# Work ahead for the next pair in another order (contexts, rows, keys, queries, values), and turned inputs in three PSUM banks

## The chip, the cores and the metric

The kernel runs on one core of a Trainium2 chip. The metric is the time of one execution on the device in microseconds (us), lower is better.

## What is computed

The input `x` has 8 batches of 128 rows of 512 numbers. Four stages follow each other, each added to `x` with a gate:

```python
x = x + tanh(g_xattn[0]) * autocorrelation(layernorm(x), ctx, ctx)            # FFT correlation, top 9 delays
x = x + tanh(g_ffn[0])   * (layernorm(x) @ (W + low rank).T + bias)           # feed-forward
x = x + tanh(g_xattn[1]) * attention(layernorm(x), ctx, ctx, w_q, w_k, w_v, w_out, mask)
x = x + tanh(g_ffn[1])   * experts(layernorm(x), A, B, Wr)                    # top 16 of 64 experts, rank 16
```

The change lies in the third stage and in what runs into it from the second. There, 32 query heads of 16 numbers share 8 key and value heads; a batch's queries come from its normalised rows, its keys and values from its context (`ctx`, 128 rows of 512).

## The kernel before, in words

The program is written out per engine: TensorE (PE), VectorE (DVE), ScalarE (ACT), GpSimd (POOL) and the DMA queue of SyncE (SP). Each engine runs its own list in order, and semaphores make one wait for another. All products keep fp32 accuracy by splitting a factor into a rounded part ("high", made by ScalarE) and the rest ("low", made by VectorE, `low`, line 719), and multiplying three times (`mm3`).

Stage three works on pairs of batches, called pair 0 to 3 here; `u` is 0 or 1 inside a pair. Before a pair can be scored, its *work ahead* must be done: both contexts turned (`("c", 0)`, `("c", 1)`), both batches' normalised rows turned (`("x", 0)`, `("x", 1)`), the queries (`("q", 0)`, `("q", 1)`: half of the heads each, for both batches), the keys (`("k", 0)`, for both batches) and the values. Turning is a transpose on TensorE into a PSUM bank, after which ScalarE writes the high part and VectorE the low part. In the kernel before, the values of batch `u = 0` are computed in the same item as the keys (`ahead_mm`, item "k"), those of `u = 1` in an item `("v", 1)`.

Queries and keys lie in SBUF with 16 numbers of a head on partitions, and the score products want them stacked otherwise. So `stack` (SP, line 339) sends `qp` (1 MB) out to `q_turn` in DRAM and `kp` (512 KB) to `k_turn`, and loads them back with other strides: per batch three DMAs of 256 KB into `qst` (line 356) and three of 128 KB into `kst` (line 361). A batch's tiles can be loaded only when the pair before has finished its scores from them (`after_group`, a wait on `less_mm`).

For pair 0 the work ahead is spread over the feed-forward of batches 2 to 5 by the table `FIRST`. For pairs 1 to 3 it runs inside the loop over the pairs (`attention(i, True)`, three rounds), by the table `AHEAD`: 16 steps `s`, one for each batch of the pair and key head. In a step TensorE computes the scores less the maxima, then the attended values of two steps before (`attend`), and then the item that `AHEAD` has for that step. `AHEAD_BANK` and `FIRST_BANK` say in which of the PSUM banks an item is made: `INPUT_BANK` (bank 2), `RING` (banks 0 and 1) or `LESS_RING` (3 and 4).

```python
AHEAD = {1: ("c", 0), 3: ("x", 0), 4: ("c", 1), 5: ("x", 1), 7: ("q", 0), 9: ("q", 1), 11: ("k", 0), 13: ("v", 1)}
```

After step 15 TensorE goes on to the next pair: `scores_for_max` (eight groups, each one matmul of the mask and two of `kst` by `qst`) waits at its first group for all six loads of that batch (`stacked[u]`), and at its second for the values (`v_set`). VectorE takes each group's row maxima (line 972); they are turned, split and sent by four small DMAs into `qst` (line 370).

Meanwhile GpSimd loads and splits the experts' weights (`split`, lines 448 to 456) in 1 MB pieces, from 155.8 us on until pair 1 is done.

Of the kernel before, what the change touches and what calls it, by code (L numbers as in the profile page):

```python
# [80 lines left out]
def flamingo_kernel(nc, x, ctx_in, mask, mask_t, gates, w_base, lora_a, lora_b, lora_w, bias, wq, wk, wv, wo,  # L81
                    moe_a, moe_b, w_router, mats, parity, out):
    with ExitStack() as st:
# [162 lines left out]
        staged += [(moe_b[:, c:c + 4, :], MB[:, :, c:c + 4, :], 3, 2.0) for c in range(0, KC, 4)]  # L246


        FIRST = {2: (("c", 0), ("c", 1)), 3: (("x", 0), ("x", 1), ("k", 0)), 4: (("q", 0), ("q", 1)), 5: (("v", 1),)}

        DELAYED_BANK, EVEN_BANK, ODD_BANK = 0, 1, 2
        CORR_BANK = 4, 3
# [10 lines left out]
        def max_bank(u, n):  # L263

            if u == 0 or n < MAX_FIRST:
# [4 lines left out]
        MAX_STEPS = 0, 1  # L270
        MAX_TURN = 3

        AHEAD = {1: ("c", 0), 3: ("x", 0), 4: ("c", 1), 5: ("x", 1), 7: ("q", 0), 9: ("q", 1), 11: ("k", 0), 13: ("v", 1)}
        AHEAD_BANK = {("x", 0): INPUT_BANK, ("x", 1): INPUT_BANK, ("c", 0): INPUT_BANK, ("c", 1): INPUT_BANK,
                      ("q", 0): RING[0], ("q", 1): RING[1], ("k", 0): INPUT_BANK, ("v", 1): RING[1]}
        FIRST_BANK = {**AHEAD_BANK, ("c", 1): RING[1], ("x", 0): RING[0], ("x", 1): LESS_RING[0]}

        def input_bank(pair, item, n):

# [9 lines left out]
        @block.sync  # L289
        def _(sp):  # L290

            for u in (0, 1):
                for p in range(4):
                    sp.sem_inc(x_new[p][u], 1)
            def rows_in(b):
                sp.dma_start(X[:, b, :], x[b]).then_inc(x_in[b], 16)

            def context_in(b):
                if b >= 2:
                    sp.wait_ge(half_mm, b - 1)  # L300
                sp.dma_start(ctx_s[:, b % 2, :], ctx_in[b % B]).then_inc(ctx_ld[b % 2], 16)

            def both_halves(b):
                v = b % SETS
                sp.wait_ge(cyc_out, 2 * b + 2)
                sp.dma_start(B1s[v][HALF + 1:S], B1s[v][1:HALF]).then_inc(cyc_twice[b % 2], 16)
                sp.dma_start(B2s[v][1:HALF], B2s[v][HALF + 1:S]).then_inc(cyc_twice[b % 2], 16)
                sp.dma_start(B2s[v][0:1], ctx_in[b, S - 1:S]).then_inc(cyc_twice[b % 2], 16)
                sp.wait_ge(half_out, 2 * b + 2)
                sp.dma_start(C1s[v][HALF:S], C1s[v][0:HALF]).then_inc(half_twice[b % 2], 16)  # L310
                sp.dma_start(C2s[v][0:HALF], C2s[v][HALF:S]).then_inc(half_twice[b % 2], 16)

            sp.dma_start(M[:, 0:2, :], mats[:, 0:2, :]).then_inc(mats_in, 16)
            context_in(0)
            rows_in(0)
            rows_in(1)
            context_in(1)
            sp.dma_start(M[:, 2:, :], mats[:, 2:, :]).then_inc(rest_in, 16)
            rows_in(2)
            both_halves(0)  # L320
            context_in(2)
            rows_in(3)
            both_halves(1)
            context_in(3)
            rows_in(4)
            rows_in(5)
            both_halves(2)
            context_in(4)
            rows_in(6)
            rows_in(7)  # L330
            for tile, src in (W0, w_base), (LA, lora_a), (LB, lora_b), (lw[:, 0:1], lora_w), (BI, bias):
                sp.dma_start(tile[:], src).then_inc(lora_in, 16)
            for tile, src in (mask_u8[:, 0, :], mask), (mask_u8[:, 1, :], mask_t), (par[:], parity):
                sp.dma_start(tile, src).then_inc(mask_in, 16)
            for b in range(LEAD, B):
                both_halves(b)
                context_in(b + 2)

            def stack(pair, after_group):

                def keys_away():
                    sp.wait_ge(k_low, pair + 1)
                    sp.dma_start(k_turn, kp[:].rearrange("p w u e n -> p w u (e n)").bitcast(F32)).then_inc(k_away, 16)

                if not after_group:
                    keys_away()
                sp.wait_ge(q_low, 2 * pair + 2)
                sp.dma_start(q_turn, qp[:].rearrange("p w u j n -> p w u (j n)").bitcast(F32)).then_inc(q_away, 16)
                if after_group:
                    keys_away()  # L350
                sp.wait_ge(q_away, 16 * pair + 16)
                for u in (0, 1):
                    if after_group:
                        after_group(u)
                    for slot, part in enumerate(SLOTS[0]):
                        sp.dma_start(qst[32 * slot:32 * slot + 32, u, :, :].bitcast(F32),
                                     q_turn.rearrange("(r p) w u n -> w u p r n", p=32)[part, u]).then_inc(stacked[u], 16)
                    if u == 0:
                        sp.wait_ge(k_away, 16 * pair + 16)
                    for slot, part in enumerate(SLOTS[1]):  # L360
                        sp.dma_start(kst[32 * slot:32 * slot + 32, u, :, :, :].rearrange("p r e n -> p r (e n)").bitcast(F32),
                                     k_turn.rearrange("(r p) w u n -> w u p r n", p=32)[part, u]).then_inc(stacked[u], 16)

            def maxima(i, u):

                sp.wait_ge(mT_low, 2 * i + u + 1)
                for e in (0, 1):
                    for part in (0, 1):
                        row = TOP_ROW + 2 * e + part
                        sp.dma_start(qst[row:row + 1, u, :, :].rearrange("p r (j n) -> p (r j) n", j=HPG).bitcast(F32),  # L370
                                     mT[16 * e:16 * e + 16, u, part, :].bitcast(F32)).then_inc(maxima_in[u], 16)

            stack(0, None)
            maxima(0, 0)
            with sp.Fori(0, PAIRS - 1) as i:
                for u in (0, 1):
                    sp.wait_ge(cT_mm[u], i + 1)
                    sp.dma_start(ctx_s[:, u, :], ctx_in[2 * i + u + 2]).then_inc(ctx_ld[u], 16)
                maxima(i, 1)

                stack(i + 1, lambda u: sp.wait_ge(less_mm, STEPS * i + GROUPS * (u + 1)))
                maxima(i + 1, 0)
            maxima(PAIRS - 1, 1)
            with sp.Fori(0, PAIRS) as i:
                for u in (0, 1):
                    sp.wait_ge(x_new[3][u], i + 2)
                    sp.dma_start(out[2 * i + u], X[:, 2 * i + u, :]).then_inc(stored, 16)
            sp.wait_ge(stored, 16 * B)
# [311 lines left out]
        def _(dve):  # L700
# [16 lines left out]
            def low(dst, whole, high):  # L717

                return v.tensor_tensor(dst, whole, high.bitcast(F32), ALU.subtract)  # L719
# [143 lines left out]
            def ahead_low(pair, item, n):  # L863
# [7 lines left out]
                elif item == "q":  # L871
                    dve.wait_ge(q_high, 4 * pair + 2 * n + 2)
                    js = slice(2 * n, 2 * n + 2)
                    for u in (0, 1):
                        last = low(qp[:, 1, u, js, :], o.rearrange("p (j u n) -> p j u n", j=2, u=2)[:, :, u, :],
                                   qp[:, 0, u, js, :])
                    last.then_inc(q_low, 1)
                elif item == "k":
                    dve.wait_ge(k_mm, pair + 1)
                    for e in (0, 1):  # L880
                        v.tensor_scalar(kf[:, :, e, :], o[:, 0:2 * S].rearrange("p (u n) -> p u n", u=2), par[:, e:e + 1], None,
                                        ALU.mult).then_inc(k_set, 1)
                    values(pair, 0)
                    dve.wait_ge(k_high, pair + 1)
                    low(kp[:, 1, :, :, :], kf[:], kp[:, 0, :, :, :]).then_inc(k_low, 1)

            def values(pair, u):
                dve.wait_ge(v_mm, 2 * pair + u + 1)
                v.tensor_copy(vx[:, u, :, 0:DH], bank[:, AHEAD_BANK["kv"[u], u], (2 + u) * S:(3 + u) * S]
                              .rearrange("p (g w) -> p g w", w=DH)).then_inc(v_set, 1)  # L890

            for u in (0, 1):
# [168 lines left out]
        def _(pe):  # L1061
# [133 lines left out]
            def ahead_mm(pair, item, n, after_maxima=None):  # L1195
# [6 lines left out]
                    transposes(o, xn[:, n, :]).then_inc(xT_mm[2], 1)  # L1202
                elif item == "c":
                    pe.wait_ge(ctx_ld[n], 16 * pair + 16 * PAIRS + 16)
                    if after_maxima is not None and n == 1:
                        pe.wait_ge(xT_low[2], 2 * pair + 1)
                    elif after_maxima is not None:
                        pe.wait_ge(mT_low, after_maxima)
                    transposes(o, ctx_s[:, n, :]).then_inc(cT_mm[n], 1)
                elif item == "q":  # L1210
# [8 lines left out]
                    last.then_inc(q_mm, 1)  # L1219
                elif item == "k":  # L1220
                    pe.wait_ge(cT_low, 2 * pair + 2)
                    values_mm(o, 0)
                    for c in range(C):
                        last = mm3(o[:, 0:2 * S], [WK[:, w, c, :] for w in (0, 1)], [cT[:, c, w, :, :] for w in (0, 1)],
                                   c == 0, c == C - 1)
                    last.then_inc(k_mm, 1)
                elif item == "v":
                    pe.wait_ge(q_low, 2 * pair + 2)
                    values_mm(o, 1)

            def values_mm(o, u):
                for c in range(C):
# [225 lines left out]
```

## Time and profile before

| | us |
|---|---|
| three runs | 477.77, 480.5, 481.44 (median 480.5) |
| the profiled execution | 477.64 |
| its span in the trace | 475.8 |
| busy in it: TensorE / VectorE / ScalarE / GpSimd | 424.3 / 268.5 / 135.2 / 119.3 |

The span runs from the first instruction of the trace to the last; some 1.8 us lie around it. Of the span, roughly 0 to 118 us belong to the first stage, 118 to 157 us to the feed-forward with pair 0's work ahead, 157 to 361 us to the attention, and the rest to the experts. A row of a timeline gives the start, the duration, the engine, the line, the operation, and in brackets how long the engine had been idle and what ended that. TensorE's busy time counts matmuls that overlap, so it reads high; waits are read better from the brackets.

### The profile page before, as it was taken

What the parts mean: (1) busy time and instruction counts of PE and PEld (TensorE: products, weight loads), DVE (VectorE), ACT (ScalarE), POOL (GpSimd) and SP (SyncE); (2) the same over time, 40 slices, a digit from 0 to 9 for tenths busy, and PEclk for the clock granted to TensorE, in tenths of its full rate; (3) what the DMA queues carried; (4) which work ended last, traced back from release to release, by engine and by line L of the source; (5) the groups of instructions that cost most, each with busy time, mean ns of one, the idle gap of its engine ahead of it and who ended that gap; (6) DMA issues with size and microseconds to landing.
All of it is one profiled execution on the core that took longest, in us unless ns stands there. A gap on an engine that the chain in (4) does not pass through costs nothing.

```text
span 475.8 us, 6880 instructions
## 1 busy us (share of the span) xinstructions
PE 424.3 (89%) x2352; PEld 334.3 (70%) x2352; DVE 268.5 (56%) x818; ACT 135.2 (28%) x274; POOL 119.3 (25%) x133
## 2 busy tenths in 40 slices
PE   6679999969998679977899979998999999999996
PEld 2445545425797559965799759996897788888884
DVE  2579999996874642335623383137515655555542
ACT  3445455422432024310333105220431111111110
POOL 2645553662862255644000000000100000000000
PEclk9979999998999889998999999999999999999999
DMA  5893222100016632484103910264000000000001
GB/s 200 254 366 111 79 68 80 34 0 1 1 45 178 148 118 83 176 230 102 47 3 128 202 48 3 88 160 85 5 1 0 1 23 22 22 14 8 23 22 44
DMA packets 18966, 38.37 MB, mean 81 GB/s; under 512 B 3305, under 2 KB 7145, under 8 KB 17537
## 3 DMA queue, kind: packets, MB, share of 16 engines
q1 hardware_dynamic: 17584, 31.09, 23.2%
q0 software_dynamic: 1072, 6.95, 4.3%
q8 instruction: 11, 0.18, 0.1%
q10 hardware_dynamic: 288, 0.07, 0.1%
q14 instruction: 11, 0.08, 0.1%
HBM read 25.29 MB, written 8.39 MB: 71 GB/s over the span
## 4 chain that ended last, share of the span: by engine, by line
PE 55%; DVE 23%; DMA 10%; issue 5%; ACT 3%; SPq 2%; POOL 1%; DVEq 0%
PE bank L1065 51%; DMA kst<-k_turn 5%; PE bank L1075 4%; DVE mx L972 3%; DMA k_turn<-kp 2%; DVE less L767 2%; DVE delay_terms L797 2%; DVE less L752 2%; DVE wts L780 1%; DVE xT L719 1%; DVE expc L772 1%; DVE delay_terms L789 1%; DVE top L759 1%; DVE top L748 1%; ACT xT L512 1%
## 5 line engine op out<-in xcount | busy, mean ns | idle before, releaser
L1065 PEld LDWEIGHTS bank<-vx,ET 128*128 128x128 f32 x512 | 66.1, 192 | 3.9
L1065 PE MATMUL bank<-never,ident_bf 128*128 128x512 bf16 x128 | 52.1, 407 | 16.7 <-DMA kst<-k_turn 9.9
L1065 PE MATMUL bank<-vx,ET 128*128 128x119 f32 x512 | 65.8, 272 | 0.0
L655 ACT ACTIVATE ET<-bank 128x512 f32<-128x512 f32 x64 | 38.1, 597 | 65.7 <-PE bank L1065 65.7
L401 POOL TENSOR_TENSOR var_eps<-mv,eps 128x1 f32 x8 | 1.5, 190 | 215.1 <-DVE mv L715 215.1
L972 DVE TENSOR_REDUCE mx<-bank 128x4 f32<-128x512 f32 x64 | 40.7, 686 | 14.4 <-PE bank L1065 13.8
L1065 PE MATMUL bank<-MB,qst 128*128 128x512 f32 x192 | 45.7, 393 | 1.0 <-DVE qst L719 1.0
L1065 PE MATMUL bank<-MA,xT 128*128 128x512 f32 x192 | 45.7, 393 | 0.0
L1065 PEld LDWEIGHTS bank<-MB,qst 128*128 128x128 f32 x192 | 35.5, 188 | 8.4 <-DVE qst L719 1.2
L1065 PEld LDWEIGHTS bank<-MA,xT 128*128 128x128 f32 x192 | 35.5, 188 | 7.2
L1065 PE MATMUL bank<-qst,kst 100*128 100x512 f32 x64 | 38.1, 597 | 0.0
L512 ACT ACTIVATE xT<-bank 128x512 fp32r<-128x512 f32 x32 | 18.7, 596 | 67.4 <-PE bank L1075 67.4
L1065 PE MATMUL bank<-kst,qst 96*128 96x256 f32 x128 | 36.3, 406 | 0.0
L1065 PEld LDWEIGHTS bank<-never,ident_bf 128*128 128x128 bf16 x128 | 13.0, 102 | 26.8 <-issue 11.9
L719 DVE TENSOR_TENSOR xT<-bank,xT 128x512 fp32r<-128x512 f32 x32 | 21.7, 683 | 16.7 <-ACT xT L512 16.7
L1065 PE MATMUL bank<-delay_terms,M 128*128 128x512 f32 x64 | 28.9, 594 | 0.8 <-DVE delay_terms L789 0.8
L1065 PEld LDWEIGHTS bank<-kst,qst 96*128 96x128 f32 x128 | 27.7, 217 | 2.3
L1065 PE MATMUL bank<-WO,xT 128*128 128x512 f32 x96 | 25.1, 405 | 1.5 <-DVE xT L719 1.5
L1036 DVE TENSOR_TENSOR X<-bank,X 128x512 f32 (+1 forms) x8 | 5.5, 692 | 35.6 <-PE bank L1065 35.6
L1065 PE MATMUL bank<-W0p,xT 128*128 128x512 f32 x96 | 25.3, 415 | 0.0
L512 ACT ACTIVATE spectra<-bank 64x512 f32<-64x512 f32 (+1 forms) x32 | 19.0, 593 | 20.1 <-DVE delay_terms L789 10.2
L1065 PE MATMUL bank<-xT,WQ 128*128 128x256 f32 x192 | 24.6, 285 | 0.0
(139 smaller groups left out, 711.3 us busy)
## 6 DMA issues: line engine op xcount, KB each, us to landing
qst<-q_turn SPq DMA_DIRECT2D x24, 256.0 KB, 5.7
ctx_s<-in_ctx SPq DMA_DIRECT2D x16, 256.0 KB, 2.9
q_turn<-qp SPq DMA_DIRECT2D x4, 1024.0 KB, 3.9
kst<-k_turn SPq DMA_DIRECT2D x24, 128.0 KB, 5.6
X<-in_x SPq DMA_DIRECT2D x8, 256.0 KB, 3.8
spectra<-spectra SPq DMA_DIRECT2D x16, 128.0 KB, 2.4
k_turn<-kp SPq DMA_DIRECT2D x4, 512.0 KB, 2.9
raw<-in_moe_a POOLq DMA_DIRECT2D x2, 1024.0 KB, 5.9
```

The source lines that it names most:

```text
L512: return a.activation(dst, src, ACT.Copy)
L655: a.activation(ET[:, s % 4, :, :], bank[:, LESS_RING[s % 2], :], ACT.Exp, scale=DH ** -0.5).then_inc(probs, 1)
L719: return v.tensor_tensor(dst, whole, high.bitcast(F32), ALU.subtract)
L748: v.max(top16[:, u, c, 0:8], corr[:, c, :]).then_inc(picked, 1)
L752: v.match_replace(less[:, 0, c, 0:S], top16[:, u, c, 0:8], corr[:, c, :], TAKEN).then_inc(less8, 1)
L759: v.max(top16[:, u, c, 8:16], less[:, 0, c, 0:S]).then_inc(picked, 1)
L767: v.match_replace(less[:, 1, c, :], top16[:, u, c, 8:16], less[:, 0, c, :], TAKEN).then_inc(picked, 1)
L797: v.tensor_tensor(delay_terms[:, 2 + n, :], bank[:, ODD_BANK, :], Cs[b % SETS], ALU.mult).then_inc(odd_prod, 1)
L972: v.reduce_max(mx[:, u, :, r, 2 * half:2 * half + 2].rearrange("p e j -> p j e"), max_bank(u, n).rearrange("p (j e s) -> p j e s", j=2, e= ...
L1036: v.tensor_tensor(X[:, b, :], bank[:, 4 * u + 2, :], X[:, b, :], ALU.add).then_inc(x_new[3][u], 1)
L1065: return t.matmul(o, l, r, start=start, stop=stop)
L1075: last = t.transpose(o[:, c * P:(c + 1) * P], src[:, c * P:(c + 1) * P], ident)
```

## The change

The tables put both contexts first, then the rows, with the keys between them, then the queries, and last the values, which become items of their own for both batches. The turned inputs of the loop go to banks 2, 1, 0 and 1 (c0, c1, x0, x1) in place of bank 2 for all four, and the waits that guarded bank 2 between them go or move. `stack` sends the keys out first and loads batch 0's keys before it waits for the queries; the queries' way is last.

```diff
-        FIRST = {2: (("c", 0), ("c", 1)), 3: (("x", 0), ("x", 1), ("k", 0)), 4: (("q", 0), ("q", 1)), 5: (("v", 1),)}
+        FIRST = {2: (("c", 0), ("c", 1)), 3: (("x", 0), ("x", 1), ("k", 0)), 4: (("q", 0), ("q", 1)), 5: (("v", 0), ("v", 1))}
...
+        AHEAD = {1: ("c", 0), 3: ("c", 1), 4: ("x", 0), 5: ("k", 0), 6: ("x", 1), 8: ("q", 0), 10: ("q", 1), 11: ("v", 0), 13: ("v", 1)}
+        AHEAD_BANK = {("c", 0): INPUT_BANK, ("c", 1): RING[1], ("x", 0): RING[0], ("k", 0): INPUT_BANK, ("x", 1): RING[1],
+                      ("q", 0): RING[0], ("q", 1): RING[1], ("v", 0): INPUT_BANK, ("v", 1): RING[1]}
+        FIRST_BANK = {**AHEAD_BANK, ("x", 1): LESS_RING[0]}
...
             def stack(pair, after_group):
...
+                sp.wait_ge(k_low, pair + 1)
+                sp.dma_start(k_turn, kp[:].rearrange("p w u e n -> p w u (e n)").bitcast(F32)).then_inc(k_away, 16)
+                if after_group:
+                    after_group(0)
+                sp.wait_ge(k_away, 16 * pair + 16)
+                keys(0)
+                sp.wait_ge(q_low, 2 * pair + 2)
+                sp.dma_start(q_turn, qp[:].rearrange("p w u j n -> p w u (j n)").bitcast(F32)).then_inc(q_away, 16)
+                sp.wait_ge(q_away, 16 * pair + 16)
+                queries(0)
+                if after_group:
+                    after_group(1)
+                keys(1)
+                queries(1)
...
                     dve.wait_ge(k_high, pair + 1)
                     low(kp[:, 1, :, :, :], kf[:], kp[:, 0, :, :, :]).then_inc(k_low, 1)
+                elif item == "v" and n == 0:
+                    values(pair, 0)
...
                     pe.wait_ge(ctx_ld[n], 16 * pair + 16 * PAIRS + 16)
-                    if after_maxima is not None and n == 1:
-                        pe.wait_ge(xT_low[2], 2 * pair + 1)
-                    elif after_maxima is not None:
+                    if after_maxima is not None and n == 0:
                         pe.wait_ge(mT_low, after_maxima)
...
                     pe.wait_ge(cT_low, 2 * pair + 2)
-                    values_mm(o, 0)
                     for c in range(C):
...
                 elif item == "v":
-                    pe.wait_ge(q_low, 2 * pair + 2)
-                    values_mm(o, 1)
+                    if n == 0:
+                        pe.wait_ge(k_set, 2 * pair + 2)
+                    else:
+                        pe.wait_ge(q_low, 2 * pair + 2)
+                    values_mm(o, n)
```

`keys(u)` and `queries(u)` hold the three loads of each kind, as before. The count of instructions is the same.

On TensorE, inside the loop, the items of the work ahead stood like this before (`ctx_s` is a context being turned, `xn` the rows, `WQ`, `WV` and `WK` the weights of queries, values and keys; the scores of the steps between are left out):

```order
L1075 MATMUL bank<-ident,ctx_s 128x128 x4
...
L1075 MATMUL bank<-ident,xn 128x128 x4
...
L1075 MATMUL bank<-ident,ctx_s 128x128 x4
...
L1075 MATMUL bank<-ident,xn 128x128 x4
...
L1065 MATMUL bank<-xT,WQ 128x256 x24
...
L1065 MATMUL bank<-xT,WQ 128x256 x24
...
L1065 MATMUL bank<-WV,cT 128x128 x12
L1065 MATMUL bank<-cT,WK 128x256 x12
```

and now, at the same place:

```order
L1078 MATMUL bank<-ident,ctx_s 128x128 x4
...
L1078 MATMUL bank<-ident,ctx_s 128x128 x4
...
L1078 MATMUL bank<-ident,xn 128x128 x4
...
L1068 MATMUL bank<-cT,WK 128x256 x12
...
L1078 MATMUL bank<-ident,xn 128x128 x4
...
L1068 MATMUL bank<-xT,WQ 128x256 x24
...
L1068 MATMUL bank<-xT,WQ 128x256 x24
...
L1068 MATMUL bank<-WV,cT 128x128 x12
```

The keys have moved from the end to the middle, in front of the second batch's rows; the second half of the queries has moved one step back, and the first batch's values stand alone behind it.

On SP's queue, inside the loop, the way out to DRAM and back stood like this before:

```order
L348 DMA q_turn<-qp 128x2048 [waits q_low]
L343 DMA k_turn<-kp 128x1024 [waits k_low]
L381 ISA [waits q_away]
L356 DMA qst<-q_turn 32x4x512 [waits less_mm]
L361 DMA kst<-k_turn 32x4x256 [waits k_away]
L361 DMA kst<-k_turn 32x4x256 x2
L356 DMA qst<-q_turn 32x4x512 [waits less_mm]
L361 DMA kst<-k_turn 32x4x256 x3
```

and now:

```order
L352 DMA k_turn<-kp 128x1024 [waits k_low]
L355 ISA [waits less_mm]
L343 DMA kst<-k_turn 32x4x256 [waits k_away]
L358 DMA q_turn<-qp 128x2048 [waits q_low]
L348 DMA qst<-q_turn 32x4x512 [waits q_away]
L343 DMA kst<-k_turn 32x4x256 [waits less_mm]
L348 DMA qst<-q_turn 32x4x512 x3
```

The keys' store and batch 0's key loads have moved ahead of the queries' store; the last loads in front of the next pair's first scores are now `qst`, and no key stands behind them.

## Rows read from the trace of the kernel before

**Rows 1.** PE timeline, first scores of each pair (start us, us, engine line op)
```profile
157.27 0.55 PE L1065 MATMUL bank<-never,ident_bf 128*128 128x512 bf16 x1 [4.04 <-DMA kst<-k_turn]
...
215.75 0.61 PE L1065 MATMUL bank<-never,ident_bf 128*128 128x512 bf16 x1 [4.95 <-DMA kst<-k_turn]
215.80 0.99 PE L1065 MATMUL bank<-kst,qst 96*128 96x256 f32 x2
...
269.54 0.39 PE L1065 MATMUL bank<-never,ident_bf 128*128 128x512 bf16 x1 [0.53 <-DMA kst<-k_turn]
269.58 0.58 PE L1065 MATMUL bank<-kst,qst 96*128 96x256 f32 x2
...
321.82 0.39 PE L1065 MATMUL bank<-never,ident_bf 128*128 128x512 bf16 x1 [0.39 <-DMA kst<-k_turn]
```

**Rows 2.** Chain of waits, the way through DRAM of pairs 0 and 1
```profile
144.73 3.85 DMA q_turn<-qp
...
210.13 5.57 DMA kst<-k_turn
```

**Rows 3.** PE timeline, turned inputs and steps of the second round
```profile
238.00 0.63 PE L1075 MATMUL bank<-ident,ctx_s 128*128 128x128 f32 x4 [0.17 <-DVE xT L719]
...
240.13 0.63 PE L1075 MATMUL bank<-ident,xn 128*128 128x128 f32 x4 [0.17 <-DVE cT L719]
240.60 0.38 PE L1065 MATMUL bank<-never,ident_bf 128*128 128x512 bf16 x1
...
241.93 0.38 PE L1065 MATMUL bank<-never,ident_bf 128*128 128x512 bf16 x1
```

**Rows 4.** DVE timeline: values, row maxima, keys, last work of a round
```profile
154.89 0.26 DVE L889 COPY vx<-bank 128x128 f32<-128x128 f32 x1
...
160.92 3.08 DVE L972 TENSOR_REDUCE mx<-bank 128x4 f32<-128x512 f32 x5 [0.18 <-PE bank L1065]
...
200.62 3.34 DVE L719 TENSOR_TENSOR kp<-kf,kp 128x512 fp32r<-128x512 f32 x1 [0.50 <-ACT kp L512]
...
257.35 0.88 DVE L881 TENSOR_SCALAR kf<-bank,par 128x256 f32<-128x256 f32 x2 [3.39 <-PE bank L1065]
...
258.92 0.69 DVE L719 TENSOR_TENSOR kp<-kf,kp 128x512 fp32r<-128x512 f32 x1 [0.50 <-ACT kp L512]
...
260.79 0.42 DVE L956 TENSOR_TENSOR xn<-bank,iden 128x256 f32<-128x256 f32 x1
```

**Rows 5.** POOL timeline, the experts' weights being split
```profile
182.59 1.89 POOL L454 CAST MA<-raw 128x2048 fp32r<-128x2048 f32 x1 [5.28 <-DMA raw<-in_moe_a]
184.56 4.57 POOL L456 TENSOR_TENSOR MA<-raw,MA 128x2048 fp32r<-128x2048 f32 x1
...
198.87 4.55 POOL L456 TENSOR_TENSOR MB<-raw,MB 128x2048 fp32r<-128x2048 f32 x1
```

**Rows 6.** PE timeline, values and keys, and the last work before new scores
```profile
147.52 5.71 PE L1065 MATMUL bank<-W0p,xT 128*128 128x512 f32 x24
...
254.30 1.54 PE L1065 MATMUL bank<-WV,cT 128*128 128x128 f32 x12
255.67 1.64 PE L1065 MATMUL bank<-cT,WK 128*128 128x256 f32 x12
...
266.18 2.83 PE L1065 MATMUL bank<-vx,ET 128*128 128x119 f32 x24
```

**Rows 7.** SP timeline, issues of the queries' store and loads
```profile
148.59 1.28 SPq L356 DMA_DIRECT2D qst<-q_turn  x3
...
253.37 0.34 SPq L348 DMA_DIRECT2D q_turn<-qp  x1
```

**Rows 8.** DMA issues of the page (KB each, median us to landing); of tile q_turn
```profile
qst<-q_turn SPq DMA_DIRECT2D x24, 256.0 KB, 5.7
...
q_turn<-qp SPq DMA_DIRECT2D x4, 1024.0 KB, 3.9
...
DMA to landing us min/median/max: 3.8/5.5/8.1
```

More of the change, by code:

```diff
@@ L271, in flamingo_kernel @@
         MAX_TURN = 3
[L273 to L276, printed above, removed]
+        AHEAD = {1: ("c", 0), 3: ("c", 1), 4: ("x", 0), 5: ("k", 0), 6: ("x", 1), 8: ("q", 0), 10: ("q", 1), 11: ("v", 0), 13: ("v", 1)}
+        AHEAD_BANK = {("c", 0): INPUT_BANK, ("c", 1): RING[1], ("x", 0): RING[0], ("k", 0): INPUT_BANK, ("x", 1): RING[1],
+                      ("q", 0): RING[0], ("q", 1): RING[1], ("v", 0): INPUT_BANK, ("v", 1): RING[1]}
+        FIRST_BANK = {**AHEAD_BANK, ("x", 1): LESS_RING[0]}
         def input_bank(pair, item, n):
@@ L339, in stack, with keys, queries @@
             def stack(pair, after_group):
[L341 to L354, printed above, removed]
+                def keys(u):
+                    for slot, part in enumerate(SLOTS[1]):
+                        sp.dma_start(kst[32 * slot:32 * slot + 32, u, :, :, :].rearrange("p r e n -> p r (e n)").bitcast(F32),
+                                     k_turn.rearrange("(r p) w u n -> w u p r n", p=32)[part, u]).then_inc(stacked[u], 16)
+                def queries(u):
                     for slot, part in enumerate(SLOTS[0]):
@@ L357, in stack @@
                                      q_turn.rearrange("(r p) w u n -> w u p r n", p=32)[part, u]).then_inc(stacked[u], 16)
[L358 to L362, printed above, removed]
+                sp.wait_ge(k_low, pair + 1)
[12 more added lines that the diff above has]
+                queries(1)
             def maxima(i, u):
@@ L882, in ahead_low @@
                                         ALU.mult).then_inc(k_set, 1)
-                    values(pair, 0)
                     dve.wait_ge(k_high, pair + 1)
                     low(kp[:, 1, :, :, :], kf[:], kp[:, 0, :, :, :]).then_inc(k_low, 1)
+                elif item == "v" and n == 0:
+                    values(pair, 0)
             def values(pair, u):
                 dve.wait_ge(v_mm, 2 * pair + u + 1)
-                v.tensor_copy(vx[:, u, :, 0:DH], bank[:, AHEAD_BANK["kv"[u], u], (2 + u) * S:(3 + u) * S]
+                v.tensor_copy(vx[:, u, :, 0:DH], bank[:, AHEAD_BANK["v", u], (2 + u) * S:(3 + u) * S]
                               .rearrange("p (g w) -> p g w", w=DH)).then_inc(v_set, 1)
```

## The prediction, made before the run

> **What bounds the kernel now.** I read the chain of waits first: through the attention it runs along TensorE, and it leaves TensorE for long only where a new pair begins, on the way of queries and keys out to DRAM and back [rows 2]. Then I read TensorE's timeline for the idle time in front of each pair's first scores. It waits 4.04 us at pair 0, 4.95 us at pair 1, 0.53 us at pair 2 and 0.39 us at pair 3, each time for `kst`, the keys, which were sent last [rows 1]. After the 4.95 us it also runs slowly at first: a group's products take 0.99 us, where they take 0.58 us at pair 2 [rows 1]. Inside a round of the loop the same timeline shows two waits of 0.17 us at the turned inputs: each turn waits until VectorE has emptied the one bank that all four share [rows 3]. Last I read VectorE, GpSimd and the DMA queue for what would be late once the keys are not.
>
> **The change, part by part.**
>
> *Banks.* A context is now turned into another bank than the rows before it. The two waits of 0.17 us go, 0.34 us in each of three rounds: 1.0 us. What the turns waited for, ScalarE's and VectorE's halves, is hidden by the steps' scores on TensorE. The new waits are cheap: c1's halves have a whole step to be ready for the keys, and the values' wait for the keys' bank comes six steps after these.
>
> *Keys early, queries last, in the loop.* The keys' store and loads now start at about step 6 and have until the round's end. They cost nothing on the path; eight steps and both query products cover them. What is late next is the queries' way. In front of the second query half TensorE now also does the keys (1.64 us [rows 6]) and one more step (240.60 to 241.93, 1.33 us [rows 3]), less the 0.34 us above: 2.63 us later. The store leaves SP at 253.37 us in round two [rows 7], so then at 256.0. It takes 3.9 us [rows 8], three issues take 1.28 us [rows 7], and the last load lands 5.7 us later [rows 8]: 10.9 us in all, at 266.9 us. TensorE is through with the pair at 266.18 + 2.83 - 0.34 = 268.7 us [rows 6]. So the queries are there 1.8 us early, and the keys long before. With the longest landing of this tile, 8.1 us [rows 8], they would be 0.6 us late. I take no wait. The 0.53 and 0.39 us go: 0.9 us. The loads of batch 1 start at the same event as before (the last step's scores) and their bytes are the same, so I price their new order at nothing. The tail that used to run into them, batch 0's keys, is gone. If they were late after all, the price would be met inside the next round, where its second batch is scored.
>
> *Pair 1.* Here the keys came late twice over: their low half took 3.34 us on VectorE in place of 0.69 [rows 4], and its load landed 5.57 us after its issue at 210.13 us [rows 2], beside the 1 MB loads of the experts' weights. With the keys early both lie off the path. The queries' way has the same 1.8 us of room in this round; what the weight loads add to it no row shows for `qst`, and the keys' load beside one landed in 5.57 us, no later than the 5.7 us that I reckon with [rows 2, 8]. So the wait of 4.95 us goes. With it goes the slow start: three groups at 0.99 - 0.58 = 0.41 us, 1.2 us together [rows 1].
>
> *The low half of the keys.* VectorE's 3.34 us ended 0.5 us after the end of a GpSimd subtraction that ran from 198.87 to 203.42 us [rows 4, 5]; the same operation takes 0.69 us when GpSimd is quiet. Both its inputs lie in SBUF, unlike those of the inputs' low halves, which read PSUM. By these rows the operation stands still until GpSimd's instruction is done. The Trainium skill ("SBUF — State Buffer", Who interferes with whom) says the same and more sharply: VectorE and GpSimd share a pair of ports as an exclusive lock, held for the whole instruction, and a tensor-tensor operation with two SBUF inputs falls under it. By the rule this change does not remove the stall, it moves it to where GpSimd happens to be; the trace agrees with the lock, with 3.34 against 0.69 us.
>
> Where would it fall? In round two the keys would start where the turn at 240.13 us stood, 0.34 us earlier, and end at 241.4; the low half starts 258.92 - 257.35 = 1.57 us later, at 243.0 [rows 3, 4, 6]. Round one lies 58.3 us earlier (200.62 against 258.92 [rows 4]), so 184.7 us, and 180.8 us once pair 0 has gained the 3.9 us below. GpSimd's cast runs from 182.59 us and its subtraction from 184.56 to 189.13 [rows 5]. So it would just miss them, but GpSimd's loads will shift too. Behind the keys VectorE makes the low half of x1, for which the first query product waits. The run of VectorE's same four pieces of work takes 257.35 to 261.21 us, 3.9 us [rows 4]; TensorE covers it with three steps and a turn, 3 x 1.33 + 0.63 = 4.6 us [rows 3]. A hit by the cast costs at most 1.9 - 0.7 = 1.2 us, a hit by the subtraction at most 4.5 - 0.7 = 3.8 us, a miss nothing. I take 0.4 us, near the miss. In the other rounds GpSimd is quiet.
>
> *Pair 0.* The first batch's values (254.30 to 255.67, 1.37 us [rows 6]) move from in front of the queries to behind them, so the queries' store leaves at 144.73 - 1.37 = 143.4 us [rows 2], and batch 0's keys load before it. Its loads then land at 143.4 + 10.9 = 154.3 us. TensorE ends the feed-forward at 147.52 + 5.71 = 153.2 us [rows 6]: nothing is added to that, the values are only moved. But the second group of scores waits for the values of batch 1, copied until 155.15 us [rows 4]. From there VectorE's row maxima set the pace, 3.08 / 5 = 0.62 us each; eight end at 160.1 us, where they ended at 160.92 + 3.08 = 164.0 us [rows 4]. That is 3.9 us. Least, if the loads land no sooner than the keys did: nothing. Most: as much again, if the small DMAs of the maxima, which follow and for which TensorE waits, meet less traffic too; no row bounds them better, and they are left at their length.
>
> *Sum.* Pair 0 3.9, banks 1.0, pairs 2 and 3 0.9, pair 1 4.95 + 1.2 - 0.4 = 5.75: 11.6 us. The profiled execution took 477.64 us, so 466.0. It is 2.9 us under the median of the three runs, 480.5, from which the same sum gives 468.9. I predict 467.0.
>
> **The rivals.**
>
> 1. *Pair 0 gains nothing.* The queries' loads share the queue with twelve loads in all, and may land at 157 us as the keys did [rows 1]. For: up to 8.1 us were seen [rows 8]. Against: batch 0's keys are out of the way. Then 11.6 - 3.9 = 7.7 us stay, 471.
>
> 2. *The lock of VectorE and GpSimd is hit in round one.* With the subtraction 3.8 us are lost, against 0.4 in the sum: 11.6 - 3.4 = 8.2 us stay, 470.5. For: the low half falls within 2 us of GpSimd's work. The page of the Trainium skill named above makes it certain if the two overlap. Against: GpSimd waits for its loads through half of that time.
>
> 3. *Given back.* TensorE reaches the second batch's scores earlier, but that batch's loads do not start earlier than the last step's scores; beside a 1 MB weight load they take longer, and pair 1's 5 us come back there. With pair 0's gain gone as well, about 3 us stay: 475, within 1%. For: the wait behind a removed one often shows only then. Against: the whole tail shifts together, loads included.
>
> 4. *Slower: the queries' way is longer than the room.* The queries are twice the bytes of the keys and now go last, in one line: store, issue, load. The place is SP's queue at the end of each round; the room there is 268.7 - 256.0 = 12.7 us, and 157.27 - 143.4 = 13.9 us at pair 0. For a length L each of three rounds loses L - 12.7 and pair 0 loses L - 13.9, against 8.1 us that go surely (5.9 of waits, 1.2 of slow start, 1.0 at the banks). It decides from 3 (L - 12.7) + (L - 13.9) = 8.1, L = 15.0 us. At 17 us it loses 12.9 + 3.1 - 8.1 = 7.9 us: 485.5. For: 1 MB and 768 KB in a row. Against: the pieces add up to 10.9 us, with the longest landing 13.3.
>
> **How the numbers follow.** Forecast 0.62, rival 1 0.16, rival 2 0.10, rival 3 0.07, rival 4 0.05. About 1%, 4.8 us, is what a measurement of this kernel can tell from no change. The forecast and rivals 1 and 2 lie beyond it: faster 0.88; rival 3 is the 0.07 within 1%, rival 4 the 0.05 slower. The range begins at 462, which is 466.0 less that second gain of 3.9 at pair 0, and reaches to 474, past rivals 1 and 2 taken from the median.
>
> **What would show it.** In the changed kernel's trace the first scores of pairs 1 to 3 should begin without a wait of more than 0.2 us for a DMA, with `kst` out of the chain; pair 0's second group should begin at about 155.3 us and the last of its row maxima end at about 160; the turns of contexts and rows should show no wait; the low half of the keys should take 0.7 us in the round of pair 1. Waits on `qst` in front of a pair's first scores would speak for rivals 1 or 4, a low half of over 1.5 us with TensorE idle in front of the first query product for rival 2, a wait on `kst` or `qst` in front of a second batch's scores for rival 3. The prediction is wrong if the time stays above 474 or if pair 1 still waits.

## The result, and the profile after

| | before | after |
|---|---|---|
| median of four runs each, us | 480.97 (477.77 to 483.01) | 474.52 (472.45 to 475.53) |
| the profiled execution, us | 477.64 | 473.61 |
| its span, us | 475.8 | 471.8 |

The ratio of after to before is 0.988, with a 95% interval of 0.984 to 0.992: the change makes the kernel faster by 1.2%, 6.4 us at the medians and 4.0 us between the two profiled executions. The prediction was 467.0 us with a range of 462 to 474, and it had 11.6 us coming; the median lies just above the range.

TensorE's timeline, at the places of [rows 1] and where it now waits in between (columns as there):

```profile
154.01 0.38 PE L1068 MATMUL bank<-never,ident_bf 128*128 128x512 bf16 x1 [0.84 <-DMA qst<-q_turn]
...
155.15 0.39 PE L1068 MATMUL bank<-never,ident_bf 128*128 128x512 bf16 x1 [0.53 <-DVE vx L892]
...
168.65 0.60 PE L1068 MATMUL bank<-never,ident_bf 128*128 128x512 bf16 x1 [5.22 <-DMA qst<-mT]
...
188.66 3.12 PE L1068 MATMUL bank<-xT,WQ 128*128 128x256 f32 x24 [2.85 <-DVE xT L721]
...
212.93 0.39 PE L1068 MATMUL bank<-never,ident_bf 128*128 128x512 bf16 x1 [1.20 <-DMA qst<-q_turn]
...
265.11 0.39 PE L1068 MATMUL bank<-never,ident_bf 128*128 128x512 bf16 x1 [0.55 <-DVE vx L892]
...
318.45 0.39 PE L1068 MATMUL bank<-never,ident_bf 128*128 128x512 bf16 x1 [0.56 <-DVE vx L892]
```

No row waits for `kst` any more, and the rows of the two turns in [rows 3] have lost their brackets. But four waits stand here that were smaller or absent before: 5.22 us for the small transfers of pair 0's maxima (3.56 before), 2.85 us in front of pair 1's first query product, 1.20 us for pair 1's query loads, and 0.55 us at the second group of pairs 2 and 3, which waits for the values. The row of the kernel before for the first of the four:

```profile
170.89 0.55 PE L1065 MATMUL bank<-never,ident_bf 128*128 128x512 bf16 x1 [3.56 <-DMA qst<-mT]
```

The 2.85 us have their cause on VectorE; its row for the low half of the keys in the same round, as in [rows 4]:

```profile
182.97 4.42 DVE L721 TENSOR_TENSOR kp<-kf,kp 128x512 fp32r<-128x512 f32 x1 [0.70 <-ACT kp L514]
```

and GpSimd's rows around it, as in [rows 5], with its last weight load:

```profile
182.29 4.54 POOL L458 TENSOR_TENSOR MA<-raw,MA 128x2048 fp32r<-128x2048 f32 x1
...
202.89 0.62 POOL L450 DMA_DIRECT2D raw<-in_moe_b  x1 [0.30 <-POOL MB L458]
```

The low half began while a subtraction of GpSimd ran, and ended 0.6 us after it. The chain of waits shows the two transfers that are late, and the store between them (start us, us, what); first the small transfer as the chain of the kernel before has it, then the changed kernel:

```profile
166.88 3.89 DMA qst<-mT
```

```profile
163.40 5.13 DMA qst<-mT
...
198.86 3.88 DMA q_turn<-qp
...
203.90 8.98 DMA qst<-q_turn
```

The last of pair 1's query loads landed 8.98 us after its issue; it was issued 1.0 us after the 1 MB weight load. The small transfers have another 1 MB weight load beside them. GpSimd's first work on the weights, its issue of that load, and SP's issue of the four small transfers, before and then after:

```profile
162.43 0.39 POOL L454 CAST WR<-raw 128x256 fp32r<-128x256 f32 x1 [5.96 <-DMA raw<-in_w_router]
...
163.92 0.56 POOL L448 DMA_DIRECT2D raw<-in_moe_a  x1 [0.30 <-POOL WR L456]
...
164.99 2.48 SPq L370 DMA_DIRECT2D qst<-mT  x4
```

```profile
159.54 0.39 POOL L456 CAST WR<-raw 128x256 fp32r<-128x256 f32 x1 [3.13 <-DMA raw<-in_w_router]
...
161.04 0.56 POOL L450 DMA_DIRECT2D raw<-in_moe_a  x1 [0.30 <-POOL WR L458]
...
161.07 2.91 SPq L372 DMA_DIRECT2D qst<-mT  x4
```

In both kernels the four go out beside that load. Its lead over the first of them was 1.07 us before and is 0.03 us now.

Last, the stretches behind two waits (columns: stretch, length, then busy time of each engine, the granted clock of TensorE, the DMA engines' share, GB/s):

```profile
168.50:174.50 6.00, 5.85 (x22) 4.44 (x23) 2.05 (x3) 2.23 (x4) 5.92 (x2) 0.55 0.00 1
...
279.50:283.50 4.00, 4.00 (x19) 3.42 (x18) 1.81 (x3) 1.79 (x3) 0.00 (x0) 0.57 0.00 0
```

0.50 of the full clock is the lower of its two levels, 1.2 GHz, and 1.00 is 2.4 GHz: TensorE ran most of these stretches at the lower one. After the first scores less the maxima the lower clock lasted 5.3 us here (168.65 to 173.9 us) and 3.5 us before (170.89 to 174.4 us); the second stretch was not there before.

Put together, TensorE was this much ahead of the kernel before at each place:

| place (before, after, us) | ahead by, us |
|---|---|
| pair 0's first maxima turned (164.06, 160.15) | 3.9 |
| first scores less the maxima (170.89, 168.65) | 2.2 |
| step 3 of round one (176.15, 174.76) | 1.4 |
| step 7 (183.63, 182.99; after has the 1.52 us of the keys behind it already) | 2.2 |
| round one's last attended values (210.80, 211.72) | -0.9 |
| pair 1's first scores (215.75, 212.93) | 2.8 |
| pair 1's first scores less the maxima (229.42, 225.20) | 4.2 |
| pair 2's second group (270.02, 265.11) | 4.9 |
| pair 3's second group (322.44, 318.45) | 4.0 |
| end of the span (475.8, 471.8) | 4.0 |

All of pair 0's gain was spent inside round one, and the end of pair 1's wait brought the kernel back ahead.

### The profile page after: what moved, and what is told of

Same layout as the page of the kernel before. It is cut to its first block, busy times and chain, and to the rows that moved or that the text cites. A ratio compares the mean times of both kernels' runs of the same rounds, so it can differ in the third digit from the quotient of the medians.

```text
span 471.8 us, 6877 instructions
## 1 busy us (share of the span) xinstructions
PE 422.4 (90%) x2352; PEld 333.3 (71%) x2352; DVE 269.7 (57%) x818; ACT 135.6 (29%) x274; POOL 119.0 (25%) x133
## 4 chain that ended last, share of the span: by engine, by line
PE 64%; DVE 18%; issue 7%; DMA 5%; ACT 2%; SPq 2%; POOL 2%; DVEq 0%; ACTq 0%
PE bank L1068 59%; PE bank L1078 4%; DVE mx L975 3%; DMA qst<-q_turn 2%; DVE less L769 1%; DVE delay_terms L799 1%; DVE less L754 1%; DMA qst<-mT 1%; DVE wts L782 1%; DVE delay_terms L791 1%; DVE xT L721 1%; DVE expc L774 1%; DVE xn L725 1%; DVE top L761 1%; DMA q_turn<-qp 1%
## 5 line engine op out<-in xcount | busy, mean ns | idle before, releaser
L1068 PE MATMUL bank<-qst,kst 100*128 100x512 f32 x64 | 39.3, 616 | 0.0
L1068 PE MATMUL bank<-kst,qst 96*128 96x256 f32 x128 | 33.7, 383 | 0.0
L1068 PEld LDWEIGHTS bank<-kst,qst 96*128 96x128 f32 x128 | 25.7, 201 | 1.8
L1068 PEld LDWEIGHTS bank<-xT,WQ 128*128 128x128 f32 x192 | 23.3, 189 | 3.0 <-DVE xT L721 3.0
```

What stands on the lines that cost most here:

```text
L1068: return t.matmul(o, l, r, start=start, stop=stop)
```

## The experiments

Two theories stood against each other: that the lost time is GpSimd's doing (its lock on VectorE, and its weight loads beside the transfers), or that the new order is too tight by itself. Each run begins from the changed kernel unless another is named. The stages ahead of the attention can end some 2 us earlier or later from one execution to the next (the feed-forward of the changed kernel ended at 153.17 us in one profile and at 155.11 us in another), so places are compared from pair 0's maxima on.

**Low half of the keys from PSUM.** VectorE makes it from the bank in which the keys lie, so that only one input is in SBUF:

```diff
-                    low(kp[:, 1, :, :, :], kf[:], kp[:, 0, :, :, :]).then_inc(k_low, 1)
+                    for e in (0, 1):
+                        last = v.scalar_tensor_tensor(kp[:, 1, :, e, :], o[:, 0:2 * S].rearrange("p (u n) -> p u n", u=2), par[:, e:e + 1],
+                                                      kp[:, 0, :, e, :].bitcast(F32), ALU.mult, ALU.subtract)
+                    last.then_inc(k_low, 1)
```

> The changed kernel with one edit: the low half of the keys is made from the PSUM bank (keys times parity, less the high half, two instructions of 128x256) and no longer from two tiles in SBUF. Theory 1 (VectorE stood still behind GpSimd's subtraction): the 4.42 us of this step in pair 1's round become about 0.9 us, the 2.85 us that TensorE is idle in front of the first query product go to under 0.2 us, the queries' store leaves SP 2.8 us earlier than at 198.86 us, and pair 1's first scores begin 2.8 to 4 us earlier than at 212.93 us. Theory 2 (the order itself is too tight: VectorE does keys, a division and the second rows' low half in a row): the step still ends late and TensorE still waits 1 us or more for the rows' low half, in all three rounds alike. Time by theory 1 about 471 us where the changed kernel has 474.5, by theory 2 no change.

Measured: 470.4 us, ratio to before 0.980 (0.975 to 0.985). VectorE's row:

```profile
184.68 0.88 DVE L887 SCALAR_TENSOR_TENSOR kp<-bank,par,kp 128x256 fp32r<-128x256 f32 x2 [0.70 <-ACT kp L514]
```

and TensorE's, first query product and pair 1's second group:

```profile
187.28 3.08 PE L1071 MATMUL bank<-xT,WQ 128*128 128x256 f32 x24
...
211.34 0.39 PE L1071 MATMUL bank<-never,ident_bf 128*128 128x512 bf16 x1 [0.55 <-DVE vx L895]
```

0.88 us, and the query product starts with no bracket at all. From pair 0's turned maxima to pair 1's second group it takes 49.1 us (162.26 to 211.34) where the changed kernel took 53.2 (160.15 to 213.40): 4.2 us, 2.85 of them the lock. Another 1.20 us are the wait at the query loads, which is gone here too: they go out from 201.34 us on, the weight load at 202.75 us. The wait for the maxima is 0.6 us shorter in this run, and the 0.55 us at the second group stand against that. Theory 1 holds.

**GpSimd waits.** VectorE's instructions stay as in the changed kernel:

```diff
+                if n == 2:
+                    pool.wait_ge(k_low, 2)
                 g.tensor_copy(parts[:, 0], w).then_inc(raw_high, 1)
```

> The changed kernel with one wait more, and VectorE's instructions untouched: GpSimd does not begin to split the second weight piece before the low half of pair 1's keys is made. Theory 1 (the lock): the low half takes 0.7 us in pair 1's round, and TensorE does not wait in front of the first query product there, as in the run with the low half from PSUM. Theory 2 (the order is too tight): TensorE waits there as in the changed kernel, 2.85 us.

Measured: 470.3 us in one run. VectorE, and then GpSimd:

```profile
185.06 0.69 DVE L723 TENSOR_TENSOR kp<-kf,kp 128x512 fp32r<-128x512 f32 x1 [0.70 <-ACT kp L516]
```

```profile
185.89 1.89 POOL L458 CAST MA<-raw 128x2048 fp32r<-128x2048 f32 x1 [8.13 <-DVE kp L723]
```

TensorE's first query product there:

```profile
187.68 3.08 PE L1070 MATMUL bank<-xT,WQ 128*128 128x256 f32 x24
```

The very instruction that took 4.42 us takes 0.69 us when GpSimd stands still, the query product has no bracket, and from turned maxima to pair 1's second group it is 49.5 us (162.22 to 211.73). So it is the meeting of the two, not the place in VectorE's list. The Trainium skill ("SBUF — State Buffer", Who interferes with whom) says that a VectorE operation with two SBUF inputs contends with a GpSimd instruction that reads SBUF. The trace agrees: 4.42 against 0.69 us, and 0.88 us with one input in PSUM while GpSimd's subtraction ran.

**First weight load held.** The low half from PSUM, and:

```diff
+                if n == 1:
+                    pool.wait_ge(maxima_in[0], 64)
                 pool.dma_start(w, src).then_inc(raw_in, 16)
```

> As the run with the low half from PSUM, and GpSimd's first 1 MB weight load waits until the maxima of pair 0's first batch have landed. Theory 1 (the small maxima transfers are slowed by the weight load that starts beside them, and the longer idle keeps TensorE's clock low for longer): TensorE's wait of 5.22 us for them falls to about 3 us (1.5 to 2 us less), and the stretch at the lower clock behind it shortens from 5.6 us towards the 3.6 us of the kernel before. Theory 2 (they are slow by themselves): the wait stays within 0.4 us of 5.22 us.

Measured: 467.3 us in one run. TensorE at pair 0's maxima, and in pair 1:

```profile
165.34 0.39 PE L1073 MATMUL bank<-never,ident_bf 128*128 128x512 bf16 x1 [2.21 <-DMA qst<-mT]
...
220.65 0.39 PE L1073 MATMUL bank<-never,ident_bf 128*128 128x512 bf16 x1 [2.73 <-DVE mx L980]
```

The wait falls from 5.22 us (4.63 in the run with the low half alone) to 2.21: theory 1. The lower clock behind it lasts 3.4 us (166.7 to 170.1 us), about as in the kernel before; it sets in 1.4 us after work has resumed. But GpSimd's later work moved too, and a new wait came: 2.73 us at pair 1's row maxima, where it had been 1.1. VectorE and GpSimd there:

```profile
217.35 2.64 DVE L727 TENSOR_SCALAR xn<-X,stats,rstd 128x512 f32 x2
```

```profile
215.73 1.96 POOL L456 TENSOR_SCALAR raw<-raw,tg 128x2048 f32<-128x2048 f32 x1 [4.95 <-DMA raw<-in_moe_b]
217.75 1.96 POOL L458 CAST MB<-raw 128x2048 fp32r<-128x2048 f32 x1
```

Two normalisations that take 0.99 us elsewhere took 2.64 us beside GpSimd's last piece, and ended 0.3 us after its cast; the row maxima stand behind them. It looks as if this work stands still behind GpSimd as well. One profile shows it; in the next run GpSimd's piece lies elsewhere, and they take 0.99 us again.

**Both weight loads held.** The edits of the run above, and:

```diff
+                if n == 3:
+                    pool.wait_ge(maxima_in[0], 128)
```

> As the run before it, and GpSimd's third 1 MB weight load waits until pair 1's first maxima have landed, so that no weight load runs beside pair 1's queries. Theory 1 (the weight load slows the queries' way): the last query load of pair 1 lands about 5.5 us after its issue in place of 8.98 us, TensorE does not wait for it, and the whole is about 468 us (474.5 less 2.8 for the lock, 1.2 for the queries, 2 to 3 for the maxima and the clock). Theory 2 (1 MB out and 768 KB in are too long for the room by themselves): the load still lands 7 us or more after its issue, and TensorE waits for it about as before.

Measured: 464.4 us, ratio to before 0.966 (0.961 to 0.972). TensorE:

```profile
165.76 0.39 PE L1075 MATMUL bank<-never,ident_bf 128*128 128x512 bf16 x1 [2.71 <-DMA qst<-mT]
...
205.87 0.39 PE L1075 MATMUL bank<-never,ident_bf 128*128 128x512 bf16 x1 [0.55 <-DVE vx L899]
```

No transfer is waited for in front of pairs 1 to 3. The loads of pair 1's first batch through `q_turn` landed after 5.4 us at most, where the changed kernel had 8.98 us: theory 1, and the same 1 MB and 768 KB fit the room well when nothing runs beside them. The time is 3.6 us below the 468 expected. This kernel is faster than the one before and the changed one, and its interval lies clear of that of the low half alone. The weights have time: GpSimd's last piece is now loaded at 233 us, and TensorE begins on the experts only behind pair 3's attention, at 349 us.

**The kernel before, low half from PSUM.** The first edit alone, on the kernel before.

> The kernel before with the low half of the keys made from the PSUM bank. Theory 1 (in the kernel before too, part of pair 1's late keys was the lock): the low half takes about 0.9 us in pair 1's round in place of 3.34, the keys' store leaves 2.5 us earlier than at 203.99 us, and TensorE's wait of 4.95 us in front of pair 1 falls to about 2.5 us. Theory 2 (that wait was the way through DRAM beside the weight load alone): it stays above 4.3 us.

Measured: 482.5 us in one run. TensorE in front of pair 1, and VectorE:

```profile
220.41 0.61 PE L1068 MATMUL bank<-never,ident_bf 128*128 128x512 bf16 x1 [4.46 <-DMA kst<-k_turn]
```

```profile
205.86 0.88 DVE L886 SCALAR_TENSOR_TENSOR kp<-bank,par,kp 128x256 fp32r<-128x256 f32 x2 [0.50 <-ACT kp L512]
```

0.88 us in place of 3.34, yet the wait shrank by 0.5 us only. In both kernels the keys' store goes out together with a weight load (203.99 and 203.71 us before, 206.76 and 206.54 us here). Theory 2 holds and theory 1 falls in this one run: before, the wait was made by the store and loads beside the weight load, and the lock hid inside it. The 482.5 us themselves say little; this execution had longer stretches of low clock at pair 0.

**Banks alone, on the kernel before.** Order and queue as before:

```diff
-        AHEAD_BANK = {("x", 0): INPUT_BANK, ("x", 1): INPUT_BANK, ("c", 0): INPUT_BANK, ("c", 1): INPUT_BANK,
+        AHEAD_BANK = {("x", 0): RING[1], ("x", 1): INPUT_BANK, ("c", 0): INPUT_BANK, ("c", 1): RING[0],
```

> The kernel before with the turned inputs of the loop in other banks (c0 in bank 2, x0 in bank 1, c1 in bank 0, x1 in bank 2) and the waits between them moved; order of items and of SP's queue as before. Theory 1 (the price of the shared bank is what stands idle in the timeline): the two waits of 0.17 us go, and a round of the loop is 0.34 us shorter. Theory 2 (a wait also costs the pipeline of matmuls around it): a round is 0.7 to 0.8 us shorter from its step 3 to its step 7. TensorE's waits for the keys in front of pairs 1 to 3 stay or grow by as much.

Measured: 479.4 us in one run. TensorE, scores of step 3 and of step 7 in round two; first the step 3 of the kernel before (its step 7 stands in [rows 3]):

```profile
234.46 0.38 PE L1065 MATMUL bank<-never,ident_bf 128*128 128x512 bf16 x1
```

```profile
237.28 0.38 PE L1065 MATMUL bank<-never,ident_bf 128*128 128x512 bf16 x1
...
244.02 0.38 PE L1065 MATMUL bank<-never,ident_bf 128*128 128x512 bf16 x1
```

6.74 us, where the kernel before takes 7.47 (234.46 to 241.93): 0.73 us in this round, and 0.71 us in round three: theory 2. The bracket of 0.17 us shows less than half of what a wait of this kind costs. The rest is overlap that is lost: in the timeline a turn begins 0.88 us after the attended values in front of it where nothing is waited for, though these take 1.05 us (241.37 and 242.25 us in this run), and 1.21 us after them with the wait (238.92 and 240.13 us before). At pair 3 the keys were then waited for longer, 0.89 us against 0.39; whether that comes of the banks is not shown, since the same wait was 0.25 and 1.04 us in other runs with the old order.

**All three edits, on the kernel before.**

> The kernel before with the three edits of the run that held both weight loads (low half from PSUM, first load behind pair 0's maxima, third behind pair 1's), and the order of before. Theory 1 (order and quiet are worth separate things): the waits in front of pair 0 (4.0 us) and at the turns stay, that in front of pair 1 falls to 0.5 us as in front of pairs 2 and 3; the time is about 472 us, some 7 us over the same edits with the new order (464.4). Theory 2 (it was all GpSimd's doing, and the order adds nothing): within 2 us of 464.4.

Measured: 469.9 us, ratio 0.976 (0.972 to 0.981). TensorE in front of the four pairs:

```profile
158.61 0.59 PE L1072 MATMUL bank<-never,ident_bf 128*128 128x512 bf16 x1 [3.78 <-DMA kst<-k_turn]
...
208.94 0.39 PE L1072 MATMUL bank<-never,ident_bf 128*128 128x512 bf16 x1 [0.54 <-DMA kst<-k_turn]
...
262.36 0.39 PE L1072 MATMUL bank<-never,ident_bf 128*128 128x512 bf16 x1 [1.48 <-DMA kst<-k_turn]
...
315.29 0.39 PE L1072 MATMUL bank<-never,ident_bf 128*128 128x512 bf16 x1 [1.04 <-DMA kst<-k_turn]
```

Quiet takes pair 1's wait from 4.95 to 0.54 us with the old order. The order is worth 469.9 - 464.4 = 5.5 us on top of that, quiet 474.5 - 464.4 = 10.1 us on top of the order. Theory 1, with a little less for the order than the 7 us expected. The waits in front of pairs 2 and 3 are longer here than in the kernel before (1.48 and 1.04 against 0.53 and 0.39 us); no run shows why.

**Old order of SP's queue, in the run with both loads held.** `stack` is that of the kernel before, the items stay in the new order.

> The run that held both weight loads, with SP's queue in the order of before (queries out, then keys, batch 0's queries loaded before its keys) and the items on the engines in the new order. Theory 1 (the queue's order matters, since 384 KB more are loaded behind the queries): the last load in front of a pair lands 1.5 to 2 us later; pair 0's first scores begin 1 to 3 us later than at 153.4 us, and pairs 1 to 3 have a wait of up to 0.5 us for kst. Theory 2 (the order of the items alone did it): no wait for kst, and pair 0's scores begin as they did.

Measured: 466.0 us in one run; the four of the run that held both loads lie from 462.59 to 466.02. TensorE in front of pair 0 in that run, and in front of pairs 0 and 3 in this one:

```profile
153.41 0.38 PE L1075 MATMUL bank<-never,ident_bf 128*128 128x512 bf16 x1 [0.61 <-DMA qst<-q_turn]
```

```profile
157.46 0.38 PE L1073 MATMUL bank<-never,ident_bf 128*128 128x512 bf16 x1 [2.86 <-DMA kst<-k_turn]
...
310.34 0.39 PE L1073 MATMUL bank<-never,ident_bf 128*128 128x512 bf16 x1 [0.66 <-DMA kst<-k_turn]
```

Pair 0's first scores begin 4 us later, but 1.8 us of that were there at the end of the feed-forward already (154.60 against 152.80 us); the queue's order makes the other 2.25 us, 2.86 against 0.61 us of wait. Pair 3 waits 0.66 us, pairs 1 and 2 do not wait for a transfer. Both theories have a part in the waits: in the loop the order of the items nearly does it, at pair 0 the queue's order does. But the time does not show the queue's order to be worth anything: from the end of the feed-forward to pair 1's second group it is 52.7 us here and 53.1 us with the new one. The maxima come sooner in this run (4.8 us from turned maxima to first scores, against 6.0), and no low clock lies behind them (granted clock 1.00 from 168.8 to 172.8 us, against 0.52 from 166.0 to 169.5 us). Why is open.

**A second profile of the changed kernel.**

> The changed kernel once more, for a second profile. Theory 1 (the low clock of 279.7 to 283.5 us in round three comes with this execution and not with the change): TensorE's waits of 2.85 us before the first query product and of about 5 us for pair 0's maxima are there again, and no stretch of low clock lies behind pair 2. Theory 2 (it belongs to the changed order): the clock falls again at the same place, and takes 1.6 us again.

Measured: 473.9 us. VectorE's low half of the keys, and TensorE:

```profile
184.50 4.21 DVE L721 TENSOR_TENSOR kp<-kf,kp 128x512 fp32r<-128x512 f32 x1 [0.70 <-ACT kp L514]
```

```profile
190.00 4.40 PE L1068 MATMUL bank<-xT,WQ 128*128 128x256 f32 x24 [2.65 <-DVE xT L721]
...
215.34 0.39 PE L1068 MATMUL bank<-never,ident_bf 128*128 128x512 bf16 x1 [0.56 <-DVE vx L892]
```

The lock is there again, with 2.65 us, and the wait for pair 0's maxima with 4.50 us. No low clock lies behind pair 2 this time; it lies behind the lock instead (0.50 from 189.5 to 192.9 us), where the query product takes 4.40 us in place of 3.1. The 1.20 us at the query loads did not return: the loads again left behind the weight load (205.34 and 204.03 us), but landed after 7.0 us at most. Theory 1: the low stretch of round three goes with the execution.

## Why the prediction was wrong, point by point

Two steps cost the most: the maxima's transfers, "left at their length", and the low half of the keys, taken as a near miss. They cost 5.0 us. The queries' loads, the values' wait and a stretch of low clock cost 3.9 us more, and the banks gave 1.2 us that were not in the sum.

*Pair 0, 3.9 us: right up to the maxima, wrong behind them.* Second group at 155.15 us, row maxima ended at 160.1: both as worked out. The step that failed is "they are left at their length". Before, too, the maxima's four small transfers went out beside GpSimd's first 1 MB load, and their old length of 3.9 us contained it. With pair 0's loads out of the way sooner, GpSimd waited 3.13 us for the router's weights in place of 5.96 (2.8 to 3.5 us in every profile with both orders new, 5.9 to 6.1 in those with both old), and the 1 MB load left 2.9 us earlier, right in front of them: 1.67 us more of wait, and 0.85 us more of low clock behind it. That the load makes them late is shown by the runs that held it (2.21 and 2.71 us of wait). How near it starts seems to set by how much: the four landed after 3.2, 4.0 and 4.4 us (medians) where the load had left 1.76, 1.07 and 0.80 us ahead of the first, all with the old orders, and after 4.8 to 5.2 us where it left within 0.3 us of it, all with the new ones. No run moved the load by itself to test that.

*The low half of the keys, 0.4 us: the mechanism right, the choice wrong.* The text had the place, the lock and the price, and then took a near miss. The low half began at 182.97 us, 2.2 us after the 180.8 worked out, mostly because of the time lost at the maxima; GpSimd's subtraction began at 182.29, 2.3 us before its old place, because its first load had left earlier. Rival 2 came true, with 2.85 us against a price of 3.8. It had 0.10. It was no rare event: in both profiles of the changed kernel, and in the run with the low half from PSUM, that work began while the subtraction ran.

*Pair 1, 4.95 + 1.2 us: mostly right.* The wait for the keys and the slow start went. 1.20 us came back on the queries in one execution of two. The lock had moved their loads behind the weight load in both; they landed after 8.98 us in the one and after 7.0 us in the other, which fits the room. "No later than the 5.7 us that I reckon with" failed with 8.98. The trace of the kernel before had the sign: its query loads for pair 1's first batch were issued from 204.53 us on, behind the weight load of 203.71 us, and landed after 7.2 to 8.1 us. The 8.1 us of [rows 8] are theirs.

*Banks, 1.0 us: right in kind, mis-sized.* 0.73 us a round, 2.2 in all: I had summed brackets. In the changed kernel itself round one takes 8.23 us from step 3 to step 7, 1.52 of them the keys, so 6.71 against 7.48 us.

*Pairs 2 and 3, 0.9 us: a wait took the place of the one removed.* The second group waits for the values' copy, 0.55 us, which before had passed during the keys' wait. I had found this wait at pair 0 and not looked for it in the loop.

*Low clock.* Not in the sum: in one profile 1.6 us in round three (steps 1 to 3 take 279.72 to 283.58 us there, 3.86 us, and 228.01 to 230.24 us, 2.23 us, in round two); in the other 1.3 us behind the lock.

In sum for the profiled execution: 11.6 + 1.2 (banks) - 1.67 - 0.85 (maxima) - 2.45 (lock beyond 0.4) - 1.2 (queries) - 1.1 (values) - 1.6 (clock) = 3.9 us, of 4.0 measured. Rival 3, the second batch's loads, did not come: no row waits for them. Rival 4 did not either; the queries' way has room wherever no weight load runs beside it.

## What to carry to other kernels

A stage that begins earlier meets other work than before: before counting a wait as gone, lay the new times over whatever runs on a clock of its own (here GpSimd's weight pieces), and if the two come within the shift of each other, make the meeting impossible, by a wait on the engine that has time, or by an operand in PSUM. Here that was worth more than the reordering: 10 us against 5.5. And where a wait is removed, ask at the same instruction what else it waits for.

## What the runs showed of the hardware that I had not expected

- In one profile two normalisations (tensor-scalar, SBUF to SBUF) took 2.64 us beside GpSimd's cast, against 0.99 us elsewhere.
- A wait cost TensorE more than its bracket: 0.73 and 0.71 us a round for two brackets of 0.17 us.
- Eight-KB transfers felt a 1 MB load beside them: with the load 0.03 us ahead the last landed 5.13 us after its issue, and TensorE waited 5.22 us; 1.07 us ahead, 3.89 and 3.56 us; with the load held, 2.56 and 2.21 us.
- TensorE's granted clock fell to its lower level (0.50) behind waits of 2.2 to 5.3 us here, but not behind every one: at the lock it fell behind 2.65 us in one profile and not behind 2.85 us in the other. It also fell once after a round in which no wait was over 1.2 us (279.7 us of the changed kernel), and not in the other profiles at that place.
